# Building the token table of a mixture of experts by matrix products instead of indirect scatters, with the routing worked out in groups of four tiles

## What was changed

The three blocks of `route` become one, without loops, and the third block's work is done for four tiles at a time between the logits of later tiles. The ring of normalised tiles has four buffers, and logits are read three tiles behind `norm`.

The table no longer goes through HBM. It is a matrix of 128 rows by 96 columns, one column for each expert and each of its three blocks of 128 slots. A choice of a token has a one-hot row over 128 positions within a block (`hot_row`, VectorE) and a row over the 96 columns that is the token's number in one place and zero elsewhere (`hot_tile`, GpSimd); TensorE sums the products of all 64 tiles and choices in PSUM, one bank part per choice. `make_table` turns the sums into the gather index `idx` and the destination `dest`, both held in SBUF. A slot's position is now row = slot mod 128, block = slot div 128; before, row = slot div 3.

GpSimd takes over the products of similarities with primary one-hots (`multiply`); ScalarE takes over the copies out of PSUM. In `experts_on_slots` SyncE's 64 table loads and its waits for gathers and sends go; GpSimd's loop is written out; `lower_slots` (nine VectorE instructions) and `move_weights` (moved out of `route`) are added to VectorE; the scatters of kept secondary choices stand, under the same flag, in front of GpSimd's first gather. The product for `comb` moves to `experts_on_all`. Semaphores of two earlier stages are cleared with those of the rotary stage.

```diff
-def scatter_tokens(pool, slot, places, table, scattered, first):
+def scatter_tokens(pool, slot, places, table, scattered):
...
+            def hot_tiles(g, half):
+                if half == 0:
+                    pool.wait_ge(valued_ready, g + 1)
+                    need(pool, tabled, g - 1)
+                c = slice(CH // 2 * half, CH // 2 * half + CH // 2)
...
+                pool.tensor_tensor(hot_tile[:, g % 2, c, :].rearrange("p c (e j) -> p c e j", j=SB),
+                                   oh_p[:, own, :].unsqueeze(3).to_broadcast([P, CH // 2, E, SB]),
+                                   valued[:, g % 2, c, :].unsqueeze(2).to_broadcast([P, CH // 2, E, SB]), ALU.mult).then_inc(tile_ready, 1)
+            def multiply(g, j):
...
+                pool.tensor_tensor(tmp[:, g % 2, j, :, :].rearrange("p (t k) e -> p t k e", k=4), sims[:, g % 2, :, :, :],
+                                   up4[:, 4 * g:4 * g + 4, j, :].unsqueeze(2).to_broadcast([P, 4, 4, E]), ALU.mult).then_inc(multiplied, 1)
...
+            for n in range(T + 9):
+                if n < T:
+                    split_rows(n)
...
+                g, r = (n - 9) // 4, (n - 9) % 4
+                if 0 <= g < GROUPS:
+                    if r < 2:
+                        hot_tiles(g, r)
+                    multiply(g, r)
...
+            def fill_table(g):
+                pe.wait_ge(row_ready, g + 1)
+                pe.wait_ge(tile_ready, 2 * g + 2)
+                for t in range(4):
+                    for k in range(SEL):
+                        last = nc.tensor.matmul(ps_tab[:, k, 0:E * SB], hot_row[:, g % 2, SEL * t + k, :], hot_tile[:, g % 2, SEL * t + k, :],
+                                                start=g == 0 and t == 0 and k == 0, stop=g == GROUPS - 1 and t == 3 and k == SEL - 1)
+                last.then_inc(tabled, 1)
...
+            def one_hots(g):
...
+                dve.wait_ge(chosen, 8 * g + 8)
+                link(dve.tensor_copy(idxf[:, tiles, :], idx8[:, tiles, :]), oh_step)
+                for hot, first in ((lo4, SEL), (up4, 0)):
+                    last = dve.tensor_tensor(hot[:, tiles, :, :], iota[:, 0:E].unsqueeze(1).unsqueeze(1).to_broadcast([P, 4, SEL, E]),
+                                             idxf[:, tiles, first:first + SEL].unsqueeze(3).to_broadcast([P, 4, SEL, E]), ALU.is_equal)
...
+            def upper_slots(g):
+                dve.wait_ge(placed_up, g + 1)
...
+                link(dve.tensor_tensor(picked[:, :, :].rearrange("p (t k) e -> p t k e", k=SEL), up4[:, 4 * g:4 * g + 4, :, :],
+                                     place[:, :, :].unsqueeze(2).to_broadcast([P, 4, SEL, E]), ALU.mult), place_step)
+                link(dve.tensor_reduce(at_slot[:, :], picked[:, :, :], AX.X, ALU.add), place_step)
+                link(dve.tensor_scalar(over[:, :], at_slot[:, :], float(P), None, ALU.is_ge), slot_step)
+                link(dve.scalar_tensor_tensor(tile_of[:, :], at_slot[:, :], float(2 * P), over[:, :], ALU.is_ge, ALU.add), slot_step)
...
+                dve.tensor_tensor(hot_row[:, g % 2, :, :], iota[:, :].unsqueeze(1).to_broadcast([P, CH, P]),
+                                  row_of[:, :].unsqueeze(2).to_broadcast([P, CH, P]), ALU.is_equal).then_inc(row_ready, 1)
...
+            def candidates(g):
+                dve.wait_ge(multiplied, 4 * g + 4)
+                dve.tensor_reduce(cand[:, :, own], tmp[:, g % 2, :, :, :], AX.X, ALU.add).then_inc(cand_ready, 1)
...
+                link(dve.tensor_reduce(best[:, own], cand[:, :, own].rearrange("p j c -> p c j"), AX.X, ALU.max), cand_step)
+                link(dve.tensor_scalar(eq[:, own], best[:, own], 0.5, None, ALU.is_lt), cand_step)
...
+                dve.tensor_tensor(kept_s[:, g % 2, :, :], oh_s[:, own, :], eq[:, own].unsqueeze(2).to_broadcast([P, CH, E]), ALU.mult).then_inc(kept_ready, 1)
...
+            for n in range(2, T + LAG):
+                if n < T:
+                    norm(n)
...
+                if n >= LAG:
+                    choose(n - LAG)
+                g, r = (n - 6) // 4, (n - 6) % 4
+                if g >= 0 and r == 0:
+                    one_hots(g)
+                if g >= 0 and r == 2:
+                    upper_slots(g)
+                if g > 0 and r == 3:
+                    candidates(g - 1)
+                if g > 1 and r == 1:
+                    lower_slots(g - 2)
+            softmax_parts()
+            upper_slots(GROUPS - 1)
+            candidates(GROUPS - 2)
+            lower_slots(GROUPS - 3)
+            weigh()
+            lower_slots(GROUPS - 2)
+            make_table()
+            candidates(GROUPS - 1)
...
+            lower_slots(GROUPS - 1)
...
-                load_indices((0, 0, 0))
-                load_indices((1, 1, 0))
...
-                    need(pool, idx_in[q], 16 * half + 16)
...
+                with pool.If(lower_kept(pool, flags) > 0):
+                    pool.wait_ge(slots_made, 1)
+                    scatter_tokens(pool, slot, held["places"].bitcast(U32), table, scattered)
...
+                    if isinstance(n, int) and n in MOVES:
+                        move_weights(MOVES[n])
...
+                lower_slots()
```

More of the change, by code:

```diff
@@ L1691, in scatter_tokens, with route @@
         pool.wait_ge(scattered[q], 16 * SEL * (B // 4))
-def route(nc, xT, comb, w8, slot, flags, rows, table, x_all, mv, rstd, ident, d):
+def route(nc, xT, w8, idx, dest, flags, held, rows, table, x_all, mv, rstd, d):
     T, K = B, TOPK
+    RING = 4
+    LAG = 3
+    GROUPS = T // 4
+    CH = 4 * SEL
+    iota, idxf, oh_s, lplace, count_u, cand, best, eq, rem, weights = (
+        held[n] for n in ("iota", "idxf", "oh_s", "lplace", "count_u", "cand", "best", "eq", "rem", "weights"))
     with ExitStack() as ctx:
@@ new lines, in route @@
+        idx8 = sb("idx8", [P, T, K], U32)
+        oh_p = sb("oh_p", [P, T * SEL, E], F16)
+        place = sb("place", [P, 4, E], F32)
+        picked = sb("picked", [P, CH, E], F32)
+        at_slot, over, tile_of, row_of = (sb(n, [P, CH], F32) for n in ("at_slot", "over", "tile_of", "row_of"))
+        which, valued = sb("which", [P, CH, SB], F32), sb("valued", [P, 2, CH, SB], F32)
+        hot_row = sb("hot_row", [P, 2, CH, P], F16)
+        hot_tile = sb("hot_tile", [P, 2, CH, E * SB], F16)
@@ new lines, in route, with _ @@
+        row_stored = [sem(f"row_stored{q}") for q in range(RING)]
+        up4 = oh_p[:, :, :].rearrange("p (t k) e -> p t k e", k=SEL)
+        lo4 = oh_s[:, :, :].rearrange("p (t k) e -> p t k e", k=SEL)
+        block = ctx.enter_context(nc.Block())
+        @block.sync
+        def _(sp):
+            sp.dma_start(raw[:, :], d["gate_w"]).then_inc(gw_in, 16)
+            sp.dma_start(iota[:, :], d["iota"]).then_inc(const_in, 16)
+            sp.wait_ge(sim_zero, 1)
+            for k in range(4):
+                sp.dma_start(simb[E * k:E * k + E, k, :], d["sim"]).then_inc(sim_in, 16)
+            for n in range(T):
+                sp.wait_ge(split, n + 1)
+                sp.dma_start(rows[P * n:P * n + P, :], xs[:, n % RING, :]).then_inc(row_stored[n % RING], 16)
+            sp.wait_ge(pool_set, 1)
+            sp.dma_start(table.rearrange("(p n) o -> p (n o)", p=P), empty[:, :]).then_inc(table_zeroed, 16)
+            sp.wait_ge(gw_in, 16)
+            sp.wait_ge(sim_in, 64)
+            sp.wait_ge(const_in, 64)
+            sp.wait_ge(table_zeroed, 16)
+            for q in range(RING):
+                sp.wait_ge(row_stored[q], 16 * T // RING)
@@ new lines, in _, with high_of, keep, keep_choices @@
+        @block.scalar
+        def _(act):
+            def high_of(n):
+                act.wait_ge(normed, n + 1)
+                need(act, tposed, n - RING + 1)
+                need(act, row_stored[n % RING], 16 * (n // RING))
+                act.activation(xs[:, n % RING, 0:D], xn[:, n % RING, :], ACT.Copy).then_inc(high, 1)
+            def keep(n):
+                act.wait_ge(tposed, n + 1)
+                act.activation(xT[:, :, P * n:P * n + P], ps_t[:, n % 2, :, :], ACT.Copy).then_inc(kept, 1)
+            def keep_choices(g):
+                act.wait_ge(oht, g + 1)
+                need(act, sim_done, g - 1)
+                act.activation(ohT[:, g % 2, :, :], ps_s[:, :, :], ACT.Copy).then_inc(oht_kept, 1)
+            def keep_sims(g):
+                act.wait_ge(sim_done, g + 1)
+                need(act, multiplied, 4 * (g - 1))
+                act.activation(sims[:, g % 2, :, :, :].rearrange("p t k e -> p t (k e)"), ps_s[:, :, :], ACT.Copy).then_inc(sims_kept, 1)
+            act.dma_start(ident32[:, :], d["ident"]).then_inc(const_in, 16)
+            act.dma_start(before[:, :], d["before"]).then_inc(const_in, 16)
+            act.dma_start(tokens[:, :], d["tokens"]).then_inc(const_in, 16)
+            act.wait_ge(gw_scaled, 1)
+            act.activation(gw_h[:, :], raw[:, :], ACT.Copy).then_inc(gw_high, 1)
+            for n in range(T + 4):
+                if n < T:
+                    high_of(n)
```

(24 more changed lines are left out.)

653 lines of the change are left out of this document (303 added, 350 removed).

## What the kernel has to compute

```python
router_logits = x @ gate_weight.T
router_probs = softmax(router_logits)
router_top_value, router_indices = top_k(router_probs, 8)
routing_weights = router_top_value / clip(sum(router_top_value), 1e-12)
sim[arange(E), arange(E)] = 1.0
prim, sec = router_indices[:, :4], router_indices[:, 4:]
sim_cand = sim[sec[:, :, None], prim[:, None, :]]
best_sim, best_i = max(sim_cand, -1), argmax(sim_cand, -1)
new_sec = where(best_sim < 0.5, sec, prim[best_i])
combine = sum(one_hot(concat([prim, new_sec]), E) * routing_weights[..., None], 1)
for each expert e:                     # D_FF = 192
    g, u = split(x @ gate_up_proj[e].T, 2)
    y += (silu(g) * u) @ down_proj[e].T * combine[:, e:e+1]
```

## The kernel as it stood

| | us |
|---|---|
| median of 3 runs | 2433.66 |
| lowest and highest run | 2420.12, 2434.95 |
| span of the profiled execution, first to last instruction | 2432.7 |

### Its profile

How to read it: one execution, slowest core, us unless ns; L and a number is a source line. 1 busy time by engine, 2 the same in 40 slices (tenths; PEclk the granted TensorE clock), 3 DMA queues, 4 the chain that set the end, 5 groups by cost and what they waited for, 6 DMA issues and landing times. The chain is left out here.

```text
span 2432.7 us, 35774 instructions
## 1 busy us (share of the span) xinstructions
PE 1999.0 (82%) x11744; PEld 765.0 (31%) x11744; DVE 1535.7 (63%) x2387; ACT 1271.7 (52%) x1893; POOL 1400.9 (58%) x929
## 2 busy tenths in 40 slices
PE   3999999999999967999749989989954109999970
PEld 1222222222222223444312222223314105665540
DVE  5555555555555576776458777778825826777757
ACT  3666666787776554554315666666634005545420
POOL 2778888788888835666142232233212766888860
PEclk8999999999999988999968999999975659999995
DMA  3122221222221091000031333223301026776648
GB/s 101 32 77 65 67 80 41 66 60 80 66 67 37 28 261 33 1 1 1 1 71 36 63 61 63 51 52 63 55 21 65 1 63 189 222 222 207 213 132 346
DMA packets 176226, 204.39 MB, mean 84 GB/s; under 512 B 52130, under 2 KB 124194, under 8 KB 173896
## 3 DMA queue, kind: packets, MB, share of 16 engines
q1 hardware_dynamic: 153480, 163.62, 24.6%
q0 software_dynamic: 17408, 33.67, 4.3%
q10 hardware_dynamic: 5184, 5.18, 0.6%
HBM read 158.95 MB, written 59.92 MB: 90 GB/s over the span
## 5 line engine op out<-in xcount | busy, mean ns | idle before, releaser
L700 DVE TENSOR_REDUCE a_negmax<-a_ps_max 128x2 f32<-128x1024 f32 x256 | 312.3, 1220 | 212.7 <-PE a_ps_max L477 212.6
L1159 DVE TENSOR_REDUCE a_negmax<-a_ps_max 128x1 f32<-128x512 f32 x512 | 328.5, 681 | 103.1 <-PE a_ps_max L1000 102.4
L1106 ACT ACTIVATE a_probs<-a_ps_st 128x512 f32<-128x512 f32 x512 | 276.2, 597 | 163.5 <-PE a_ps_st L1027 163.1
L618 ACT ACTIVATE a_probs<-a_ps_st 128x1024 f32<-128x1024 f32 x256 | 262.4, 1025 | 164.0 <-PE a_ps_st L497 164.0
L430 POOL TENSOR_TENSOR a_added_up<-a_added_up,a_probs 128x1024 f32<-128x1024 f32 x128 | 301.8, 2358 | 10.1 <-ACT a_probs L618 7.8
L508 PE MATMUL a_ps_o<-a_probs,a_values 128*64 128x512 f32 x1024 | 276.2, 618 | 0.0
L430 POOL TENSOR_TENSOR a_added_up<-a_probs 128x1024 f32<-128x1024 f32 x64 | 150.5, 2351 | 151.0 <-ACT a_probs L618 150.9
L1000 PE MATMUL a_ps_max<-a_k_st,a_q_st 96*128 96x512 f16 x512 | 204.6, 401 | 30.1 <-issue 24.6
L1027 PE MATMUL a_ps_st<-a_q_st,a_k_st 97*128 97x512 f16 x512 | 197.5, 390 | 1.4 <-ACT a_probs L1106 1.3
L43 PE MATMUL s_gu<-s_xT,s_gu_h 128*128 128x384 f16 x768 | 189.3, 329 | 1.9 <-DVE s_xT L2282 1.9
L955 POOL TENSOR_TENSOR a_heads_out<-a_plain,a_inverse 128x512 f32<-128x512 f32 x32 | 40.7, 1272 | 247.8 <-DMA a_inverse<-a_dram_inverse 239.1
(11 more groups left out here) (438 smaller groups left out, 4434.9 us busy)
## 6 DMA issues: line engine op xcount, KB each, us to landing
s_raw<-in_guT SPq DMA_DIRECT2D x32, 768.0 KB, 4.9
m_y_tok<-f_nothing SPq DMA_DIRECT2D x16, 1024.0 KB, 10.0
c_yg<-m_y_tok SPq DMA_DIRECT2D x16, 1024.0 KB, 7.9
a_inverse<-a_dram_inverse SPq DMA_DIRECT2D x124, 128.0 KB, 3.0
a_ctx_in<-in_ctx SPq DMA_DIRECT2D x32, 256.0 KB, 3.2
a_w_raw<-in_wgT SPq DMA_DIRECT2D x32, 256.0 KB, 3.0
a_w_raw<-in_wuT SPq DMA_DIRECT2D x32, 256.0 KB, 3.1
a_w_raw<-in_wdT SPq DMA_DIRECT2D x32, 256.0 KB, 2.8
```

What stands on the lines that cost most here:

```text
L618: act.activation(probs[:, s % RING, :, :], ps_st[:, :, :], ACT.Exp).then_inc(exped, 1)
L700: dve.tensor_reduce(negmax[:, v % 2, :, i % KD], ps_max[:, :, :], AX.X, ALU.max, negate=True).then_inc(maxed, 1)
L1106: act.activation(probs[:, s // HG % 3, s % HG, :], ps_st[:, s % BANKS, :], ACT.Exp, scale=DH1 ** -0.5).then_inc(exped, 1)
L1159: dve.tensor_reduce(negmax[:, g % 2, at:at + 1], ps_max[:, i % BANKS, :], AX.X, ALU.max, negate=True).then_inc(maxed, 1)
```

## On the chip

The edit saved 3.4% of the run time.

The changed kernel takes 2343.77 us, the median of 4 runs (2340.92 to 2348.01); the kernel before, measured beside it, 2426.89. The ratio is 0.9663, 95% interval 0.9631 to 0.9695.

What follows compares the result with a forecast made beforehand. The prediction took GpSimd's 64 serial scatters, which the first gather waits for, to bound the routing's end, with VectorE next. Span 2432.7 - 63.5 (routing ending at 1919, not 1982.5) + 1.0 = 2370.2 us, range 2342 to 2398.

Steps and rivals of the forecast that it cites:

- What bound the kernel: End of the routing: 64 serial indirect scatters on GpSimd, about 1.27 us apart, hold up the first gather and TensorE.
- VectorE's sum: New routing block: VectorE's instructions add up to 73.7 us, plus 9 of waits; floor of the routing's end 1895.5.
- Interference: Routing: VectorE and GpSimd wait for each other's whole instructions; 23.6 us taken, bounds 0 and 42.
- my walk: Routing: both engines' queues followed in program order, alternating; 8.9, 5.5 and 4.7 us per group, 2 tail, 2.5 first tiles.
- rival 2: Routing: VectorE and GpSimd serialised throughout, `hot_tiles` slower by 1.6; routing ends at 1946, kernel 2397 us; chance 0.16.
- From the routing's end to the first expert: Block end, flag, branch, memsets and gather between routing and experts: kept at 23.5 us, bounds 19 and 27.
- The experts: Experts' stretch: no change, though a pace of 10.35 or 11.35 us throughout would move it some 16 us either way.
- Rival 3: Experts' stretch: all experts at the slow pace, 16 us more, kernel 2386 us; chance 0.06.
- The sum: Whole kernel: span 2432.7, less 63.5 for the routing, plus 1.0 to the median, gives 2370.2 us.
- Rival 1: Routing: VectorE and GpSimd hardly disturb each other; routing ends near 1897, kernel 2348 us; chance 0.13.
- Rival 4: GpSimd's broadcast products, above all `hot_tiles`, run by short runs, not elements; slower than before, about 2507 us; chance 0.03.
- Rival 5: Before the first gather: kept-secondaries flag is set, 64 scatters run after all, 94 us, kernel 2464; chance 0.02.

## Afterwards

### Why the prediction was right, and where not

**What bound the kernel.** Right: the scatters ended last and were serial, 81.6 us in front of the gather when put back; 64 at 1.27 is what the earlier trace rows gave. With the loop that takes their place the routing is 71.6 shorter; I had 63.5. I did not say that VectorE was the next bound, only 25.7 ahead of them, so that most of the gain hung on the regrouping.

**VectorE's sum.** 73.7 of work and 9 of waits against some 70 and 12: the uncovered waits are 2.5 for the constants, 2.2 and 3.1 for the counts (I had 3 each) and 4.2 for logits, which I had not. `norm` was 0.51 alone and not 0.57. The mechanism that I gave for it, VectorE alone sets the end, is shown in one direction: more work on VectorE or more interference lengthens the routing nearly one for one. In the other it is not, for three runs with less work on VectorE were no shorter. The step that failed is "the end of the routing is set by VectorE" for the part up to the ninth logits: there VectorE waits for the chain of one tile through the other engines, 4.2 in the changed kernel and 11.2 once ScalarE, which stands in that chain, had the normalisations too. I had not asked what is late next. What would bound that part if nothing were loaded in exchange stays open.

**Interference.** The mechanism was right, the term mis-sized: 23.6 forecast, 17 measured, inside my bounds of 0 to 42. Of that, GpSimd's own instructions were shorter than I took them: 1.15 for 1.18 to 1.22, and 1.50 for 1.77. The places were not all those of my walk: `m_eq`, of 16 elements, which it does not name, was stretched by 2.8 in all (0.17 to 1.44 each), and `picked` by 0.5 in all, where it had 1.0 for one group. The Trainium skill (SBUF — State Buffer, Who interferes with whom) says that a reduction on VectorE doesn't contend with GpSimd, and that where two instructions do, the one issued first holds the shared ports; the four reductions of 2.27 to 2.29 and `hot_tiles` of 3.48 behind `hot_row` agree. Its rule on offloading (Perfetto Trace Analysis, Optimizing Scalar/DVE Operations), by which rival 2 would have come out, didn't decide here: with `multiply` back on VectorE the routing is 9.1 longer.

**From the routing's end to the first expert.** Missed: I kept 23.5 (bounds 19 to 27), it is 14.9. The 9.02 in front of the memset had the last scatters' landing in it (3.12, as I read the run with the scatters put back), and without scatters only 2.4 of it is left; the other 3.5 no run takes apart. I took "the same code" for the same time and didn't ask what that wait was waiting for. `lower_slots` stood in front of the first weights' split and met the third gather (1.92 for 1.0); no run shows what that cost.

**The experts.** I put them at no change and at 16 either way. This pair of profiles shows -10.9, with the late pace of the earlier trace rows gone; part of it comes from the change (the table read once) and part from which execution of the kernel before was profiled. Rival 3, all experts slow, did not happen; I had no rival with all of them at the quick pace.

**The sum.** The span is 23.3 under the one that I forecast (2369.2): 8.1 from the routing, 8.4 from its end to the first expert, 10.9 from the experts, less 3.7 for the later layer norm, 0.3 at the end and rounding. The three gains went the same way, the second by a term outside its bounds of 19 to 27; that the time still lies in the range is in part luck, for its low end was set for vanishing interference and a quicker pace of the experts. Rival 1 named 2348, nearly the time, for another reason: interference did not vanish. Rival 4 is out, for `hot_tiles` goes by elements. Rival 5 is out, as no scatter ran; its price of 94 was 108 when tried.

### What to carry to other kernels

A chain of small indirect DMAs costs its count times its spacing in front of whatever reads the result, whether or not its indices lie in the table, and its landing on top; summing one-hot products on TensorE trades it for work that other engines can share. How much that brings depends on the engine that ends next: here VectorE ended only 25.7 ahead of the chain, and its work had to be regrouped as well. When a stage is rebuilt around one engine, find the second bound before planning to relieve the first, and see what the engine that takes the work over is already part of: here the normalisations moved from VectorE to ScalarE came back as VectorE's waits in three runs. And profile the unchanged kernel twice before explaining a difference in a stage that the change hardly touches.

### What the runs showed of the hardware

A scatter whose indices all lie outside the table still takes 0.97 and a gap of 0.30. GpSimd's product over 768 16-bit elements with inner runs of three takes 1.50, no more per element than one over 512 f32 elements in runs of 32 (1.15). And two engines that block each other can settle into either of two paces with the same program: 10.35 per expert and later 11.35 in one execution of the kernel before.
